# Image attention with fp16 values, split exponentials and products one pair behind

## The chip, the cores and the metric

One core of a Trainium2 chip. The metric is the device time of one execution in microseconds (us), the median of several runs.

## What is computed

The program is a chain of two attention-and-feed-forward layers. The change touches one stage of the second layer, the cross attention of text on image, cut here to what matters:

```python
def bitnet_linear(x, W, b):
    qW = sign(W) * (abs(W) > 0.5 * w_scale)
    qx = clip(round(x / i_scale), -128, 127)
    return einsum('...i,oi->...o', qx, qW) * (w_scale * i_scale) + b

for Wa, ba in ((W_att0, b_att0), (W_att1, b_att1)):
    kv = bitnet_linear(image_embeds, Wa, ba)
    k = concatenate([kv, kv], axis=-1)
    scores = einsum('bse,bpe->bsp', fused, k) / sqrt(e)
    attn = softmax(scores, axis=-1)
    fused = fused + 0.1 * einsum('bsp,bpe->bse', attn, k)
```

There are 16 images, 64 text rows each, 1601 image positions and 128 channels. The quantised image embeddings are whole numbers up to 128 in size. The kernel therefore attends with them directly and applies the weights of `W_att` to queries before and to sums after.

## The kernel before

The stages run one after another, each in a block with one program per engine. `xattn1` (L1517) makes the second layer's cross attention: `vision` quantises the image data in three levels, the last of which leaves the whole numbers twice in SBUF, as `k.Q3` (bf16, channels on partitions) and as `k.V` (fp32, positions on partitions, 13 blocks of 128; PE transposes at L1198, ACT writes at L1226 and L1228). `text_queries` follows, then `image_attention` (L1292) twice, and `quantised_ffn`.

`image_attention` works on eight pairs of images (`PAIRS`). The 64 queries of each image of a pair fill one half of the 128 partitions. PE first multiplies the text by the weights (L1322), and DVE splits the result in three bf16 parts `U` (`split_queries`, L1400 to L1408). Then for each pair:

- `scores` (L1326 to L1336), PE: 24 matmuls, three parts times two images times four banks, into PSUM banks 0 to 3. It waits for the exponential of the pair before (`e_done`).
- DVE: one maximum over all 1601 columns (L1419), its product with the scale (L1421).
- ACT: one exponential over 1601 columns into `PR` (L1384) that also sums each row; the sum is read out by an instruction of its own (ACTIVATION_READ_ACCUMULATOR). Then four copies (L1391).
- `sums` (L1338 to L1360), PE: 13 fp32 transposes in four groups (L1346) into banks 4, 5, 6 and again 4, each group copied by ACT to `PT` (fp32); then 26 fp32 products with `PT` held stationary and `V` moving (L1356), into bank 7.
- `normalise` (L1412), DVE: reciprocal of the row sum and the scaled result into `O` (L1415).

PE issues in the order scores(p+1), transposes(p), values(p). At the end PE transposes `O` (L1369), DVE copies it (L1428), PE multiplies by `qattC` (L1374), and DVE adds the result to `FU` (L1431, L1432). All order between the engines is by semaphores written out by hand, and each engine runs its own list in order. No DMA is issued in this stage.

## Time and profile before

| what | value |
|---|---|
| median of 3 runs | 1080.01 us (1079.73 to 1080.28) |
| the profiled execution | 1079.87 us, its span 1078.1 us |
| PE matmul busy | 828.6 us (77%) |
| PE weight loads busy | 522.6 us (48%) |
| DVE busy | 698.9 us (65%) |
| ACT busy | 533.1 us (49%) |
| POOL busy | 315.8 us (29%) |
| mean granted clock of PE | 0.815 of full speed |

Engines: PE is TensorE (PEld its weight loads), DVE VectorE, ACT ScalarE, POOL GpSimd. A row of a timeline gives the start and the length in us, the engine, the line and operation, output<-inputs, shape and count, and in brackets the idle time before it with what ended it. Neighbouring instructions of one line are merged to one row, whose length runs to the end of the last. fp32 matmuls show as two records each. A row of busy time by stretch gives start and end of the stretch, its length, the busy time (and number of instructions) of PE, PEld, DVE, ACT and POOL, the clock granted to PE as a share of 2.4 GHz (0.50 is 1.2 GHz), the DMA share and GB/s.

### The profile page before, as it was taken

To read this page: it belongs to the slowest core of one execution; us is meant where nothing else is said; L and a number is where in the kernel's file an instruction comes from. 1 tells how busy PE (TensorE), PEld (TensorE's weight loads), DVE (VectorE), ACT (ScalarE), POOL (GpSimd) and SP (SyncE) were. 2 spreads that over 40 slices of the span, in tenths; PEclk is the share of its full clock that TensorE was granted. 3 is DMA by queue.
4 is the path that set the end of the run, shared out by engine and by line. 5 is a ranking of instruction groups with operands and counts; after the bars stand their busy time and mean duration, and the time that the engine had idled before them with its cause. 6 is when DMAs were issued, how large, how long until landed. Compare 5 with 4: busy or idle time off the path is not lost. (4 is left out here: it accounts for less than half of the span.)

```text
span 1078.1 us, 24051 instructions
## 1 busy us (share of the span) xinstructions
PE 828.6 (77%) x9741; PEld 522.6 (48%) x9744; DVE 698.9 (65%) x1081; ACT 533.1 (49%) x886; POOL 315.8 (29%) x367
## 2 busy tenths in 40 slices
PE   4579999999999999969785715355669879645697
PEld 1236666656656565532364301113528658423486
DVE  4467777777777777644366459898753343455996
ACT  2237667676666767722300039795625335233343
POOL 5765544444444541000640012223300000000910
PEclk9559999999999999966965755555569989866698
DMA  7322323322322112000000067000000000032000
GB/s 218 94 70 71 86 73 85 82 73 71 93 72 71 48 48 48 3 1 0 1 2 1 0 162 203 0 0 1 0 0 2 1 2 2 1 132 105 1 2 21
DMA packets 17824, 52.39 MB, mean 49 GB/s; under 512 B 4667, under 2 KB 7355, under 8 KB 17083
## 3 DMA queue, kind: packets, MB, share of 16 engines
q1 hardware_dynamic: 17723, 50.95, 17.4%
q8 instruction: 75, 1.23, 0.5%
q14 instruction: 26, 0.21, 0.1%
HBM read 30.70 MB, written 0.52 MB: 29 GB/s over the span
## 5 line engine op out<-in xcount | busy, mean ns | idle before, releaser
L447 DVE TENSOR_REDUCE MP<-PS 128x2 f32<-128x800 f32 (+1 forms) x256 | 244.0, 989 | 105.4 <-PE PS L303 104.7
L405 ACT ACTIVATE PB<-PS 128x512 f32<-128x512 f32 (+1 forms) x416 | 225.6, 594 | 126.7 <-PE PS L270 126.0
L270 PE MATMUL PS<-QD,KX 128*128 128x256 f16 (+1 forms) x832 | 131.8, 277 | 2.0 <-ACT PB L405 0.6
L284 PE MATMUL PS<-PB,VX 128*32 128x192 f32 (+1 forms) x1664 | 110.5, 338 | 0.7 <-ACT PB L405 0.7
L303 PE MATMUL PS<-KX,QC 32*64 32x400 f16 (+1 forms) x1024 | 83.4, 362 | 13.5 <-DVE MP L447 8.6
L519 POOL CAST K<-KF 128x512 f16<-128x512 f32 x64 | 33.1, 518 | 182.2 <-ACT KF L413 181.6
L1078 POOL PARTITION_ALL_REDUCE gall<-gmax x6 | 2.1, 358 | 271.4 <-DVE gmax L1071 188.2
L270 PEld LDWEIGHTS PS<-QD,KX 128*128 128x128 f16 (+1 forms) x832 | 65.4, 99 | 31.6 <-ACT PB L405 8.3
L1149 DVE TENSOR_REDUCE AM<-VS (+1 forms) x32 | 58.2, 1820 | 8.8 <-ACT VS L1220 8.0
L1213 ACT CAST Q<-QI 96x1089 bf16<-96x1089 int8 (+1 forms) x32 | 35.0, 1100 | 56.3 <-DVE QI L1144 55.3
L521 POOL TENSOR_TENSOR K<-KF,K 128x512 f16<-128x512 f32 x64 | 60.6, 947 | 5.1
L288 PE MATMUL PS<-PB,VX 128*32 128x64 f32 (+1 forms) x1664 | 61.5, 219 | 0.0
L288 PEld LDWEIGHTS PS<-PB,VX 128*32 128x32 f32 (+1 forms) x1664 | 54.3, 110 | 13.6
L284 PEld LDWEIGHTS PS<-PB,VX 128*32 128x32 f32 (+1 forms) x1664 | 33.1, 108 | 46.4 <-issue 23.9
L1144 DVE TENSOR_SCALAR QI<-VS,rsc 128x1601 int8 (+3 forms) x48 | 54.2, 1132 | 1.4 <-POOL Q L1178 1.4
L1220 ACT ACTIVATE VS<-PS,pack_all,osc 128x1601 f32 (+1 forms) x32 | 53.8, 1681 | 2.0 <-PE PS L1193 1.9
L1193 PE MATMUL PS<-Q,qd2v 96*128 96x512 bf16 x64 | 24.0, 533 | 38.7 <-POOL Q L1178 19.5
L1391 ACT COPY PT<-PS 128x512 f32<-128x512 f32 x64 | 27.4, 515 | 49.9 <-PE PS L1346 49.9
L512 POOL TENSOR_TENSOR CL<-CT,CH 96x1601 f16<-96x1601 f32 x16 | 51.6, 3228 | 1.3
L303 PEld LDWEIGHTS PS<-KX,QC 32*64 32x64 f16 x1024 | 23.8, 104 | 58.0 <-DVE MP L447 30.3
L1419 DVE TENSOR_REDUCE mxa<-PS 128x1 f32<-128x1601 f32 x16 | 29.2, 1825 | 30.5 <-PE PS L1334 30.5
L1356 PE MATMUL PS<-VS,PT 128*64 128x128 f32 (+1 forms) x832 | 49.0, 275 | 0.0
(312 smaller groups left out, 1743.6 us busy)
## 6 DMA issues: line engine op xcount, KB each, us to landing
KX<-K SPq DMA_DIRECT2D x192, 100.1 KB, 2.4
CT<-in_ctxT SPq DMA_DIRECT2D x16, 600.4 KB, 4.4
VS<-in_ctxT SPq DMA_DIRECT2D x16, 600.4 KB, 5.0
W<-in_W1T SPq DMA_DIRECT2D x1, 2048.0 KB, 9.8
W<-in_W2T SPq DMA_DIRECT2D x1, 2048.0 KB, 13.3
pack_early<-in_pack_early SPq DMA_DIRECT2D x1, 1613.5 KB
raw<-in_pack_raw SPq DMA_DIRECT2D x1, 1152.0 KB, 12.0
lists<-in_lists SPq DMA_DIRECT2D x1, 1024.0 KB, 4.6
```

The source lines that it names most:

```text
L270: last = nc.tensor.matmul(PS[0:rows_of(c), 4 + half, 256 * (j % 2):256 * (j % 2) + 256], KX[b % 3][:, j, c * P:c * P + rows_of(c)], QD[b % ...
L284: nc.tensor.matmul(PO[32 * j:32 * j + 32, 0:192], VX[b % 3][0:kv, at:at + 32], pb[0:kv, 256 * j:256 * j + 192], start=(c == 0), stop=(c == ...
L288: last = nc.tensor.matmul(PO[32 * j:32 * j + 32, 192:256], VX[b % 3][0:kv, at:at + 32], pb[0:kv, 256 * j + 192:256 * j + 256], start=False ...
L303: last = nc.tensor.matmul(PS[64 * half:64 * half + 64, 2 * (i % 2) + r, 0:w], QC[own, b, 2 * jp + half, :], KX[b % 3][own, 2 * jp + half, ...
L405: nc.scalar.activation(PB[(b2 + c) % 3][0:kv, BANK * half:BANK * half + BANK], PS[0:kv, 4 + half, :], ACT.Exp, scale=scale).then_inc(exp_d ...
L447: nc.vector.tensor_reduce(k.MP[:, 4 * jp + 2 * hp:4 * jp + 2 * hp + 2, n], PS[:, 2 * (i % 2):2 * (i % 2) + 2, 0:KPIECES4[n][1]], AX.X, ALU ...
L512: nc.gpsimd.tensor_tensor(CL[b % 2][:, :], CT[b % 2][:, :], CH[b % 2][:, :], ALU.subtract).then_inc(split_done, 1)
L521: nc.gpsimd.tensor_tensor(K2[b % 2][:, o:o + w], KF[:, o:o + w], K1[b % 2][:, o:o + w], ALU.subtract).then_inc(k2_done, 1)
L1144: nc.vector.tensor_scalar(QI[j][0:rows, :], src, k.rsc[0:rows, level:level + 1], None, ALU.mult).then_inc(qi_ready, 1)
L1149: nc.vector.tensor_reduce(k.AM2[:, bass.ds(level * B + b, 1)], V[:, bass.ds(b, 1), 0:KV].rearrange("p b n -> p (b n)"), AX.X, ALU.max, app ...
L1220: nc.scalar.activation(V[:, bass.ds(b, 1), 0:KV].rearrange("p b n -> p (b n)"), src, ACT.Identity, bias=bias, scale=k.osc[:, level:level + 1],
L1356: last = nc.tensor.matmul(ps[half_of(b), 7, 0:P], PT[0:kv, c * P + 64 * (b % 2):c * P + 64 * (b % 2) + 64], k.V[0:kv, b, c * P:(c + 1) * P ...
```

## The change

- **Values as fp16.** ACT writes the whole numbers in fp16 (`V16`, the first half of `V`'s space). The second half (`spare`) now holds two tiles `PR` for the exponentials, two tiles `PT` and the tile `DG`.
- **Exponentials in two fp16 parts.** ACT copies each group of transposes to fp16 (high), DVE subtracts this copy from the fp32 value in PSUM and writes the rest as fp16 (low). The exponentials are made 1024 times as large (`LN_1024` in the bias).
- **Products turned round.** For each image and block the 128x128 values are stationary, and high and low part of the image's 64 queries (128 columns) move. Result: channels on partitions, so the transposes of `O` go. `collect` on DVE adds the two halves.
- **Maximum and exponential in two pieces** of 1024 and 577 columns; scores of the next pair wait for the pieces one by one.
- **Order.** PE issues scores(p+1), transposes(p), values(p-1). DVE's order is largest(p+1), collect(p-2), low(p); ACT's is high(p), exponentials(p+1).
- **Division at the end.** DVE makes diagonal tiles of the reciprocal sums, PE multiplies ones by them, and DVE multiplies the output by this in two halves.

The core of the diff, its added lines (what they replace stands in the function above):

```diff
+LN_1024 = 6.931471805599453
...
+        PR = [k.spare[:, KV * i:KV * i + KV] for i in range(2)]
...
+        pieces = [(0, 2 * BANK), (2 * BANK, KV - 2 * BANK)]
+        scored = ps[:, 0:4, :].rearrange("p a n -> p (a n)")
         def half_of(b):
...
                 def scores(p):
...
+                        if p >= 1 and n % 2 == 0:
+                            pe.wait_ge(e_done, 2 * (p - 1) + n // 2 + 1)
                         for term in range(3):
                             for b in (2 * p, 2 * p + 1):
                                 last = nc.tensor.matmul(ps[half_of(b), n, 0:w], U[term][:, b * T:(b + 1) * T],
...
+                        if n % 2 == 1:
+                            last.then_inc(sc_full, 1)
+                def turn(p):
                     for gi, (c0, m, bank) in enumerate(groups):
+                        if gi == 0:
+                            pe.wait_ge(e_done, 2 * p + 1)
+                        if gi == 2:
+                            pe.wait_ge(e_done, 2 * p + 2)
...
+                        before = 4 * p + 1 if gi == 3 else 4 * (p - 1) + (4 if gi == 0 else gi + 1)
+                        if before > 0:
+                            pe.wait_ge(high_done, before)
+                            pe.wait_ge(low_done, before)
                         for c in range(c0, c0 + m):
...
+                                                       PR[p % 2][:, c * P:c * P + rows_of(c)], k.ident[:, :])
...
+                def values(p):
+                    pe.wait_ge(high_done, 4 * p + 4)
+                    pe.wait_ge(low_done, 4 * p + 4)
...
+                    for i in range(2):
+                        for c in range(NC):
...
+                            last = nc.tensor.matmul(ps[:, 7, i * P:(i + 1) * P],
+                                                    k.V16[0:kv, 2 * p + i, c * P:(c + 1) * P],
+                                                    PT[p % 2][0:kv, c, i, :, :], start=(c == 0), stop=(c == NC - 1))
...
+                    turn(p)
+                    if p >= 1:
+                        values(p - 1)
+                values(PAIRS - 1)
+                pe.wait_ge(diag_ready, 1)
...
+                    nc.tensor.matmul(ps[:, 2 + half, :], k.ones[:, :],
+                                     DG[:, 4 * half:4 * half + 4, :].rearrange("p g q -> p (g q)"), start=True,
+                                     stop=True)
+                for half in range(2):
+                    pe.wait_ge(o_read, PAIRS // 2 * (half + 1))
+                    nc.tensor.matmul(ps[:, half, :], k.qattC[a][:, :], OT[:, half * BANK:(half + 1) * BANK],
+                                     start=True, stop=True).then_inc(out_full, 1)
             @block.scalar
             def _(act):
+                def exponentials(p):
+                    for i, (o, w) in enumerate(pieces):
+                        if i == 0:
+                            act.wait_ge(max_ready, p + 1)
+                            if p >= 2:
+                                act.wait_ge(t_full, 4 * (p - 1))
+                        nc.scalar.activation(PR[p % 2][:, o:o + w], scored[:, o:o + w], ACT.Exp,
+                                             bias=nmx[:, p:p + 1], scale=sc[:, 0:1],
+                                             accum_out=den[:, i, p:p + 1]).then_inc(e_done, 1)
+                def high(p):
                     for gi, (c0, m, bank) in enumerate(groups):
...
+                        if p >= 2 and gi == 0:
+                            act.wait_ge(o_full, p - 1)
...
+                        nc.scalar.copy(PT[p % 2][0:rows, c0:c0 + m, :, 0, :],
+                                       ps[0:rows, bank, 0:m * P].rearrange("p (c b q) -> p c b q", c=m, b=2)).then_inc(
+                                           high_done, 1)
+                exponentials(0)
+                for p in range(PAIRS):
+                    high(p)
+                    if p + 1 < PAIRS:
+                        exponentials(p + 1)
             @block.vector
             def _(vec):
...
                 def split_queries(half):
...
+                def largest(p):
+                    for i, (o, w) in enumerate(pieces):
+                        vec.wait_ge(sc_full, 2 * p + i + 1)
+                        v.done(nc.vector.tensor_reduce(mx[:, i:i + 1], scored[:, o:o + w], AX.X, ALU.max))
+                    v.settle()
+                    v.step(nc.vector.tensor_reduce(mx[:, 0:1], mx[:, :], AX.X, ALU.max, negate=True))
+                    nc.vector.tensor_scalar(nmx[:, p:p + 1], mx[:, 0:1], sc[:, 0:1], LN_1024, ALU.mult,
+                                            ALU.add).then_inc(max_ready, 1)
+                    vec.wait_ge(max_ready, p + 1)
+                def low(p):
+                    for gi, (c0, m, bank) in enumerate(groups):
+                        vec.wait_ge(high_done, 4 * p + gi + 1)
+                        rows = rows_of(c0 + m - 1)
+                        part = PT[p % 2][0:rows, c0:c0 + m, :, :, :]
+                        nc.vector.tensor_tensor(part[:, :, :, 1, :],
+                                                ps[0:rows, bank, 0:m * P].rearrange("p (c b q) -> p c b q", c=m, b=2),
+                                                part[:, :, :, 0, :], ALU.subtract).then_inc(low_done, 1)
+                def collect(p):
+                    vec.wait_ge(o_full, p + 1)
+                    parts = ps[:, 7, 0:2 * P].rearrange("p (b h q) -> p b h q", b=2, h=2)
+                    to = OT[:, 2 * p * T:2 * (p + 1) * T].rearrange("p (b q) -> p b q", b=2)
+                    v.step(nc.vector.tensor_copy(to, parts[:, :, 0, :]))
+                    nc.vector.tensor_tensor(to, to, parts[:, :, 1, :], ALU.add).then_inc(o_read, 1)
...
+                largest(0)
+                split_queries(1)
...
+                    if p + 1 < PAIRS:
+                        largest(p + 1)
+                    if p >= 2:
+                        collect(p - 2)
+                    low(p)
+                vec.wait_ge(e_done, 2 * PAIRS)
+                v.step(nc.vector.tensor_tensor(dsum[:, :], den[:, 0, :], den[:, 1, :], ALU.add))
+                v.step(nc.vector.reciprocal(rden[:, :], dsum[:, :]))
+                nc.vector.tensor_tensor(DG, k.ident.unsqueeze(1).broadcast_to([P, PAIRS, P]),
+                                        rden[:, :].unsqueeze(2).broadcast_to([P, PAIRS, P]),
+                                        ALU.mult).then_inc(diag_ready, 1)
+                collect(PAIRS - 2)
+                collect(PAIRS - 1)
+                for half in range(2):
+                    cols = slice(half * BANK, (half + 1) * BANK)
+                    vec.wait_ge(out_full, half + 1)
+                    v.step(nc.vector.tensor_copy(OT[:, cols], ps[:, 2 + half, :]))
+                    v.step(nc.vector.tensor_tensor(OT[:, cols], ps[:, half, :], OT[:, cols], ALU.mult))
+                    v.step(nc.vector.tensor_scalar(OT[:, cols], OT[:, cols], sc[:, 1:2], k.b_att[a], ALU.mult, ALU.add))
+                    v.step(nc.vector.scalar_tensor_tensor(k.FU[:, cols], OT[:, cols], 0.1, k.FU[:, cols], ALU.mult,
+                                                          ALU.add))
...
+            k.V16 = flat_v[:, 0:B * SLOT // 2].bitcast(F16).rearrange("p (b n) -> p b n", b=B)
+            k.spare = flat_v[:, B * SLOT // 2:]
```

## Rows read from the trace of the kernel before

**Rows 1.** Busy time by stretch (columns: see above), the two image attentions.
```profile
789.50:863.20 73.70, 63.63 (x728) 48.10 (x728) 29.01 (x45) 28.47 (x49) 0.00 (x0) 0.91 0.01 1
863.20:934.90 71.70, 61.50 (x728) 47.36 (x728) 29.01 (x45) 27.19 (x48) 0.00 (x0) 0.95 0.01 1
```
**Rows 2.** Timeline, one pair of images: start, length, engine, line (first attention).
```profile
813.01 1.66 PE L1346 MATMUL PS<-pack_all,PRB 128*128 128x128 f32 x13
...
813.12 1.82 DVE L1419 TENSOR_REDUCE mxa<-PS 128x1 f32<-128x1601 f32 x1 [1.49 <-PE PS L1334]
...
813.71 1.71 ACT L1391 COPY PT<-PS 128x512 f32<-128x512 f32 x4 [3.25 <-PE PS L1346]
...
814.61 3.06 PE L1356 MATMUL PS<-VS,PT 128*64 128x128 f32 x52
...
815.30 1.71 ACT L1384 ACTIVATE PRB<-PS,nmx,sca 128x1601 f32<-128x1601 f32 x1
...
816.88 0.21 ACT L1384 ACTIVATION_READ_ACCUMULATOR PRB<-PS,nmx,sca 128x1 f32 x1
...
817.50 2.22 PE L1334 MATMUL PS<-Q,U 128*64 128x512 bf16 x24
...
819.65 1.66 PE L1346 MATMUL PS<-pack_all,PRB 128*128 128x128 f32 x13
```
**Rows 3.** Waits within the two attentions: total us, times, longest us.
```profile
ACT PT L1391 <- PE PS L1346: 49.9, 16, 4.3
...
DVE mxa L1419 <- PE PS L1334: 30.5, 16, 4.3
```
**Rows 4.** Timeline of PE, expert layer, 12 products from first to last.
```profile
1040.34 0.22 PE L1716 MATMUL PS<-W2H,HH 128*128 128x128 f16 x1
...
1040.95 0.22 PE L1716 MATMUL PS<-W2H,HL 128*128 128x128 f16 x1
```
**Rows 5.** Timeline, single passes of DVE and ACT in other places.
```profile
441.83 0.29 DVE L499 TENSOR_TENSOR XNT<-PS,rden 128x128 f32<-128x128 f32 x1
...
788.19 1.20 ACT L1271 ACTIVATE FU<-PS,pack_all,osc 128x1024 f32<-128x1024 f32 x1 [4.02 <-PE PS L1263]
...
792.75 0.69 DVE L1405 TENSOR_TENSOR XNT<-PS,U 128x512 f32<-128x512 f32 x1
...
793.48 0.43 DVE L1406 CAST U<-XNT 128x512 bf16<-128x512 f32 x1
```
**Rows 6.** Timeline, end of the first attention.
```profile
850.76 1.66 PE L1346 MATMUL PS<-pack_all,PRB 128*128 128x128 f32 x13
...
855.66 0.35 DVE L1415 TENSOR_SCALAR XN<-PS,rdn 128x128 f32<-128x128 f32 x1
...
861.88 1.23 DVE L1432 SCALAR_TENSOR_TENSOR FU<-XNT,FU 128x1024 f32<-128x1024 f32 x1
```
**Rows 7.** Busy time by stretch: vision level, attention, end of the last loop.
```profile
750.00:770.00 20.00, 17.05 (x120) 12.81 (x120) 18.58 (x19) 14.60 (x19) 9.50 (x9) 0.50 0.00 0
820.00:850.00 30.00, 30.00 (x408) 25.54 (x408) 11.74 (x18) 16.67 (x29) 0.00 (x0) 1.00 0.01 2
1068.50:1072.00 3.50, 1.66 (x35) 1.57 (x33) 1.82 (x6) 0.00 (x0) 0.00 (x0) 0.99 0.00 0
1072.00:1073.50 1.50, 1.24 (x13) 0.98 (x10) 0.73 (x2) 0.00 (x0) 0.00 (x0) 0.50 0.00 0
```
**Rows 8.** Timeline of PE: scores at both clocks, products at half clock.
```profile
794.69 4.22 PE L1334 MATMUL PS<-Q,U 128*64 128x512 bf16 x24 [1.07 <-DVE U L1407]
...
868.42 2.24 PE L1334 MATMUL PS<-Q,U 128*64 128x512 bf16 x24 [1.12 <-DVE U L1407]
...
874.58 3.58 PE L1334 MATMUL PS<-Q,U 128*64 128x512 bf16 x24 [3.92 <-ACT PRB L1384]
...
1072.40 0.31 PE L1730 MATMUL PS<-YH,PUT 128*128 128x128 f16 x1
...
1072.93 0.31 PE L1730 MATMUL PS<-YL,PUT 128*128 128x128 f16 x1
```

More of the change, by code:

```diff
@@ L1225, in collect @@
                             whole, m = (NC - 1) * P, rows_of(NC - 1)
-                            nc.scalar.copy(V[:, bass.ds(b, 1), 0:whole].rearrange("p b n -> p (b n)"),
+                            nc.scalar.copy(k.V16[:, bass.ds(b, 1), 0:whole].rearrange("p b n -> p (b n)"),
                                            turned[:, 0:whole])
-                            nc.scalar.copy(V[0:m, bass.ds(b, 1), whole:SLOT].rearrange("p b n -> p (b n)"),
+                            nc.scalar.copy(k.V16[0:m, bass.ds(b, 1), whole:SLOT].rearrange("p b n -> p (b n)"),
                                            turned[0:m, whole:SLOT]).then_inc(v_ready, 1)
@@ L1349, in sums @@
                     if p >= 1:
                         pe.wait_ge(o_read, p)
-                    for gi, (c0, m, bank) in enumerate(groups):
-                        pe.wait_ge(t_copied, 4 * p + gi + 1)
-                        for c in range(c0, c0 + m):
+                    for i in range(2):
+                        for c in range(NC):
                             kv = rows_of(c)
-                            for b in (2 * p, 2 * p + 1):
-                                last = nc.tensor.matmul(ps[half_of(b), 7, 0:P],
-                                                        PT[0:kv, c * P + 64 * (b % 2):c * P + 64 * (b % 2) + 64],
-                                                        k.V[0:kv, b, c * P:(c + 1) * P],
-                                                        start=(c == 0), stop=(c == NC - 1))
+                            last = nc.tensor.matmul(ps[:, 7, i * P:(i + 1) * P],
+                                                    k.V16[0:kv, 2 * p + i, c * P:(c + 1) * P],
+                                                    PT[p % 2][0:kv, c, i, :, :], start=(c == 0), stop=(c == NC - 1))
@@ L1365, in _ @@
                         scores(p + 1)
-                    sums(p)
-                pe.wait_ge(o_read, PAIRS)
-                for t in range(NT):
-                    last = nc.tensor.transpose(ps[:, 2 + t // 4, (t % 4) * P:(t % 4 + 1) * P], O[:, t, :],
-                                               k.ident[:, :])
-                last.then_inc(ot_full, 1)
-                pe.wait_ge(ot_ready, 1)
-                for half in range(2):
-                    last = nc.tensor.matmul(ps[:, half, :], k.qattC[a][:, :], OT[:, half * BANK:(half + 1) * BANK],
-                                            start=True, stop=True)
@@ L1378, in _ @@
             @block.scalar
             def _(act):
-                for p in range(PAIRS):
-                    act.wait_ge(max_ready, p + 1)
-                    if p >= 1:
-                        act.wait_ge(t_full, 4 * p)
-                    nc.scalar.activation(PR[:, :], ps[:, 0:4, :].rearrange("p a n -> p (a n)")[:, 0:KV], ACT.Exp,
-                                         bias=nmx[:, p:p + 1], scale=sc[:, 0:1], accum_out=den[:, p:p + 1]).then_inc(e_done, 1)
+                def exponentials(p):
[7 more added lines that the diff above has]
+                                             accum_out=den[:, i, p:p + 1]).then_inc(e_done, 1)
@@ L1386, in _ @@
+                def high(p):
                     for gi, (c0, m, bank) in enumerate(groups):
                         act.wait_ge(t_full, 4 * p + gi + 1)
-                        if p >= 1:
-                            act.wait_ge(o_full, p)
+                        if p >= 2 and gi == 0:
+                            act.wait_ge(o_full, p - 1)
                         rows = rows_of(c0 + m - 1)
-                        nc.scalar.copy(PT[0:rows, c0 * P:(c0 + m) * P], ps[0:rows, bank, 0:m * P]).then_inc(t_copied, 1)
+                        nc.scalar.copy(PT[p % 2][0:rows, c0:c0 + m, :, 0, :],
+                                       ps[0:rows, bank, 0:m * P].rearrange("p (c b q) -> p c b q", c=m, b=2)).then_inc(
+                                           high_done, 1)
@@ L1398, in _ @@
                 v.step(nc.vector.tensor_scalar(sc[:, 0:1], sc[:, 1:2], C ** -0.5, None, ALU.mult))
-                out = ps[:, 0:2, :].rearrange("p a n -> p (a n)")
                 def split_queries(half):
```

44 lines of the change are left out of this document (11 added, 33 removed).

## The prediction

> **What bounds the kernel now.** I first read the busy shares over the two image attentions, the only stage whose code runs differently in time. They take 73.7 and 71.7 us of the 1078.1 us span, and TensorE (PE) is busy for 63.6 and 61.5 us of that [rows 1]. Next the timeline of one pair of images [rows 2]: PE transposes the exponentials of pair 1 at 813.01, sums values from 814.61, runs the scores of the next pair from 817.50, and starts the next transposes at 819.65. One pair is thus 6.64 us: transposes 1.60, values 2.89, scores 2.15, with no gap. The first seven transposes of an attention are six such steps. The waits say the same from the other side: VectorE (DVE) and ScalarE (ACT) spend their idle time waiting for PE [rows 3]. Before the change PE is the bound in the middle; only the first scores and the end are chains of single steps.
>
> **Values on PE.** Removed per pair: 26 fp32 products, 2.89 us. Added: 26 products of 128x128 fp16 weights with 128 columns. Twelve such products of the expert layer start 0.61 us apart from first to twelfth, 55.5 ns each [rows 4]; 26 x 0.0555 = 1.44 us. PE's own work per pair falls to 1.60 + 1.44 + 2.15 = 5.19 us. If nothing else changed, this would give 1.45 us x 16 = 23 us. The Trainium skill, "TensorE: Matmul & The Clock Gate", section on the back-to-back issue gap, gives about 81 ns for such a product with its weight load; by that rule the values would take 2.1 us and the forecast would rise by about 7 us. The row is of the same shape and form, so I use the row.
>
> **The new chain through VectorE.** What decides is the order in which each engine gets its work. Scores of pair p+1 are finished at a moment that I call S, and PE then begins the transposes of pair p. The fourth group shares a PSUM bank with the first, and now waits until DVE has subtracted the first group (low_done), not only until ACT has copied it. In DVE's queue that subtraction stands behind the maximum of p+1 and behind collect(p-2).
> Prices: a reduce of 1601 columns takes 1.82 us [rows 2], a subtraction of 16-bit from PSUM values of 512 columns 0.69 [rows 5]; both fit one column per 1/0.96 ns plus 0.157 us. So 1024 columns take 1.22, 577 take 0.76, and 128 take 0.29, as the row of L499 does [rows 5].
> DVE: the first two banks of scores are full 0.66 us before S (0.775 us of scores are left, 0.11 us until DVE sees them). Piece one lasts to S+0.56, piece two to S+1.35, the small reduce and the bias 0.38 to S+1.73, collect (two of 0.29 and their gaps) 0.65 to S+2.38, and the first subtraction to S+3.10. PE has finished three groups at S+1.48 and stands idle for about 1.7 us.
> Then PE's fourth group runs from S+3.16 and is out at 3.43, ACT copies it from 3.49 and is free at 3.64. The exponentials of p+1 are queued behind this copy on ACT. Piece one is 1.20 us (a 128x1024 pass with bias and scale, row of L1271), and with the accumulator read 1.28 [rows 2, 5]: it ends at S+4.92. Values of p-1 run beside it, 3.28 to 4.73. Scores of p+2 start at 4.97 and take 2.15. The next S is S+7.12, against 6.64 before: +0.48 us per pair, though PE has 1.45 us less to do. ACT is not the bound (1.6 us of copies and 2.2 of exponentials in 7.1), nor is the second exponential piece: it ends at S+5.8, before banks 2 and 3 are wanted at S+6.3.
>
> **Fill and first pairs, at zero extra clock cost.** The maximum in two pieces and scores released by half an exponential bring the first transposes forward: the maximum by 0.4 us where the first scores run at full clock and by 0.9 where they run at half (1.22 us of it lie beside scores, 0.16 are added by the second instruction), the release by 0.5 (1.28 against 1.79 us), on average 1.1 per attention. Pair 1 has no collect (7.12 - 0.65 = 6.47 us); pair 0 has none either, and its banks fill earlier against S, since its scores run at half clock (6.0 us). Together that is 0.8 less than before. Four full steps follow: +1.9.
>
> **The end.** From the seventh transposes (846.2, which is 4.6 before the eighth at 850.76: values and transposes) the old kernel needs 16.9 us to 863.1. The last 7.6 us of it, from the last scaling at 855.5, are transposes, a copy, two products and two DVE passes of 1024 columns [rows 6]. The new one: the last transposes wait for DVE at S+4.9; the subtractions of the last pair run to 8.7; then DVE makes the diagonal tile (reduce of the sums 0.4, one pass of 1024 columns 1.22) before collect(6), 10.9; and PE's values(7) wait for that collect, 11.0 to 12.5. Ones-product 1.7, two output products 0.86 each, and DVE's four passes of 512 columns twice, 2.65 each, end at 20.6. That is +3.7 us per attention. The 1024-column pass that the diagonal needs is no gain over the transposes it replaces.
> The V16 write of ACT in the last vision level is the same passes with narrower output, 0 (if narrower writes cost more, they hide beside DVE, busy 18.6 of 20 us in that level against ACT's 14.6 [rows 7]). No DMA is moved, and the old tiles PRB and PT only change place.
> Sum at full clock: 2 x (-1.1 - 0.8 + 1.9 + 3.7) = +7.4 us.
>
> **What the new idle time does to PE's clock.** This I expect to cost more. Between 820 and 850 us PE is busy throughout and the granted clock is 1.00. In the last loop of the kernel PE was busy for 1.66 us of a stretch of 3.5, in 128-column fp16 products after a wait for DVE, and then the clock fell to 0.50 [rows 7]. The new loop has this pattern in every pair: 1.7 us idle and short dense runs of the same products. Transposes may not help either: from 750 to 770 us PE was 85% busy with transposes and the clock stayed at 0.50 [rows 7]. The Trainium skill, "TensorE: Matmul & The Clock Gate", Part 4 on PE-mode transposes, says that they do not count as activity for the full clock; by that rule, 3.3 of the 7.1 us of a pair are as good as idle. The trace's bf16 transposes agree; for fp32 ones no row tells.
> Price from rows at either level: scores take 4.22 us at half clock, 2.24 at full, and 3.6 when the clock comes back under way [rows 8], so +1.4 where one pass is caught, 2.0 where all of it is. Values at half clock are 26 x 0.106 = 2.76 us (products of L1730, five in 0.53 us [rows 8]), +1.3 less 0.2 of slack. A half clock makes PE dense again and brings the clock back, so it will alternate. Of the 14 score passes that follow such a wait I take about ten as caught at 1.4: +14. From below nothing is lost, from above 14 x 2.0 = +28.
>
> **Rivals.**
> 1. Chain and falling clock (my forecast): +7 + 14 = +21; range of the case +11 to +33. Chance 0.52.
> 2. The chain alone, clock kept at 1.00: +4 to +11, 1087. For it: PE still has 5.2 us of work in 7.1, and the 1.12 us that PE waits at 868 does not lower the clock of the scores behind it [rows 8]. Against: rows 7. Chance 0.26.
> 3. Faster: the DVE queue does not hold PE up. Place: the wait of the fourth transposes. It needs DVE's path (S-0.66 to S+3.10) to be shorter: the break-even point is about 0.6 us less per pair; if reduces and subtractions ran at half their price (as a 512-column cast from SBUF, 0.43 against 0.69, does) the path shrinks by 1.3 us, copies, exponentials and scores set 5.9 us a pair, and the time is about 1087 - 2 x 5 x 1.2 = 1075. Against: every PSUM read of DVE [rows 2, 5] costs full price, also the one with a 16-bit operand. Chance 0.13.
> 4. No change: gains of the fill and a partly shorter chain balance the end, within 2 us of 1080. Chance 0.05. The remaining 0.04 is a clock at half nearly throughout, above 1112.
> That the change does not do what it says: values could fail to reach 55 ns a product. At 81 to 100 ns values end at S+5.4 to S+5.9, after the exponential, and each pair is 0.5 to 1 us longer; this lies in the range of case 1.
>
> **Numbers.** The profiled execution took 1079.87 us (span 1078.1 and 1.8 around it), 0.1 under the median of 1080.01; what follows is counted from it. Forecast 1079.9 + 7.4 + 14 = 1101. The range 1083 to 1112 takes in case 2 and all but the upper end of case 1, 0.8 together. A measurement of this kernel tells about 0.2% (2.2 us) from no change. Faster 0.13, same 0.05, slower 0.82.
>
> **What would show it.** In the changed profile: PE idle about 1.7 us before the fourth transposes of each pair, released by DVE's subtraction; DVE's largest piece one at 1.22 us and piece two at 0.76; 26 values within 1.45 us where the clock is 1.00; the granted clock of the attentions well under the present 0.91 and 0.95, near 0.75; attentions of about 84 and 82 us. I am wrong if the fourth transposes are not released by DVE, if pairs are under 6.6 us, or, for the larger part, if the clock stays at 1.00 between fill and end.

## The result and the profile after

The changed kernel takes 1089.87 us (median of four runs, 1088.14 to 1090.44) against 1079.87 before (1079.67 to 1080.28): ratio 1.0091, 95% interval 1.0074 to 1.0108, so about 10 us slower. The direction of the change and the place and size of the new wait are as forecast; what was forecast for the clock, +14 us, came out at a quarter of that. The profiled execution took 1090.37 us (span 1088.5, 0.5 above the median).

Busy time by stretch, changed kernel: first the two attentions (from the start of the projection products to the last scaling pass), then their inner loops. Columns as in [rows 1]: length, PE, PE weight loads, DVE, ACT, POOL, granted clock.
```profile
789.43:867.73 78.30, 56.09 (x516) 37.57 (x516) 51.04 (x101) 31.96 (x65) 0.00 (x0) 0.89 0.00 1
867.73:945.12 77.39, 54.58 (x516) 37.02 (x516) 51.06 (x102) 30.68 (x64) 0.00 (x0) 0.92 0.00 1
812.30:852.30 40.00, 30.78 (x362) 23.93 (x358) 27.92 (x59) 22.20 (x47) 0.00 (x0) 1.00 0.01 1
889.70:929.70 40.00, 30.68 (x362) 23.80 (x354) 27.92 (x59) 22.21 (x47) 0.00 (x0) 1.00 0.00 1
```
Against [rows 1] PE is busy for 7 us less in each attention, and yet each lasts longer. From the projection products to the last pass the old attentions take 73.2 us (789.87 to 863.11) and 71.2 (863.65 to 934.80), the new ones 78.3 and 76.8 (868.29 to 945.12), which with 0.02 more between them is +10.7; the span of the profiled execution grew by 10.4. In the loops PE stands idle for a quarter of the time and the clock is 1.00 all the same.

Timeline of one pair in the second attention, changed kernel (start, length, engine, line; in brackets the idle time before it and what ended it):
```profile
895.67 1.89 DVE L1449 TENSOR_REDUCE mxa<-PS 128x1 f32<-128x1024 f32 x2 [2.13 <-PE PS L1348]
...
896.32 1.53 PE L1366 MATMUL PS<-pack_all,VS 128*128 128x128 f32 x12
...
897.60 0.16 DVE L1451 TENSOR_REDUCE mxa<-mxa 128x1 f32<-128x2 f32 x1
897.79 0.21 DVE L1452 TENSOR_SCALAR nmx<-mxa,sca 128x1 f32<-128x1 f32 x1
898.04 0.29 DVE L1469 COPY XNT<-PS 128x128 f32<-128x128 f32 x1
...
898.57 2.07 DVE L1461 TENSOR_TENSOR VS<-PS,VS 128x512 f16<-128x512 f32 x4
...
899.40 0.30 PE L1366 MATMUL PS<-pack_all,VS 128*65 128x128 f32 x1 [1.55 <-DVE VS L1461]
...
899.53 1.62 PE L1378 MATMUL PS<-VS 128*128 128x128 f16 x26
899.73 0.26 ACT L1419 CAST VS<-PS 65x128 f16<-65x128 f32 x1 [1.16 <-PE PS L1366]
899.89 1.20 ACT L1409 ACTIVATE VS<-PS,nmx,sca 128x1024 f32<-128x1024 f32 x1
...
901.33 2.24 PE L1348 MATMUL PS<-Q,U 128*64 128x512 bf16 x24 [0.18 <-ACT VS L1409]
...
903.50 1.53 PE L1366 MATMUL PS<-pack_all,VS 128*128 128x128 f32 x12
```
Read from S = 896.32, where the scores are finished and the transposes begin. DVE does maxima, small maximum, bias and the collection in a row, then the first subtraction; PE waits 1.55 us for it and issues the fourth transposes at S+3.08. They release the fourth copy, the copy the exponential (S+3.57), the exponential the next scores, and the next transposes come at S+7.18 (7.10 from 917.69 to 924.79). In [rows 2] the same step took 6.64 without a gap. The 26 values products end 1.62 us after the first began, the pace of [rows 4].

The waits say it from the other side. Changed kernel, both attentions: who waited for whom, us in total, times, longest.
```profile
ACT VS L1419 <- PE PS L1366: 48.1, 30, 3.7
DVE mxa L1449 <- PE PS L1348: 35.6, 19, 3.4
...
PE PS L1366 <- DVE VS L1461: 19.2, 15, 1.6
```
The first two answer to [rows 3]; the third is new: 15 waits of PE for DVE, 19.2 us, more than the 14.5 us of PE work that the change removed. Of the last stretch of an attention the timeline of the second shows this:
```profile
924.79 1.53 PE L1366 MATMUL PS<-pack_all,VS 128*128 128x128 f32 x12
...
933.45 1.23 DVE L1484 TENSOR_TENSOR VS<-pack_all,rdn 128x1024 f32<-128x1024 f32 x1
934.60 0.28 DVE L1469 COPY XNT<-PS 128x128 f32<-128x128 f32 x1
...
935.35 1.62 PE L1378 MATMUL PS<-VS 128*128 128x128 f16 x26 [1.73 <-DVE XNT L1470]
...
944.43 0.69 DVE L1495 SCALAR_TENSOR_TENSOR FU<-XNT,FU 128x512 f32<-128x512 f32 x1
```
From the seventh transposes to the end are 20.3 us, 16.9 before. The diagonal's pass stands ahead of a collection for which PE waits 1.73 us. And here are passes of scores in the changed kernel, the first two of them caught, which means that they ran wholly or partly at half clock:
```profile
808.91 3.68 PE L1348 MATMUL PS<-Q,U 128*64 128x512 bf16 x24 [1.54 <-ACT VS L1409]
...
873.10 4.01 PE L1348 MATMUL PS<-Q,U 128*64 128x512 bf16 x24 [1.06 <-DVE U L1443]
...
887.57 2.24 PE L1348 MATMUL PS<-Q,U 128*64 128x512 bf16 x24 [1.55 <-ACT VS L1409]
```
The first row is the third pass of scores of the first attention, the second the first pass of the second attention. At full clock both take 2.24: the third pass does in the second attention (887.57), the first pass did in the kernel before [rows 8]. So the two cost 1.4 and 1.8 us, both at the start of an attention.

### The profile page after: what moved, and what is told of

Read it like the earlier page. It is cut to its first block and busy times, and to the rows that moved or that the text cites. A ratio compares the mean times of both kernels' runs of the same rounds, so it can differ in the third digit from the quotient of the medians.

```text
span 1088.5 us, 23365 instructions
## 1 busy us (share of the span) xinstructions
PE 813.9 (75%) x9317; PEld 501.9 (46%) x9320; DVE 743.1 (68%) x1193; ACT 540.0 (50%) x918; POOL 315.4 (29%) x367
## 5 line engine op out<-in xcount | busy, mean ns | idle before, releaser
L1449 DVE TENSOR_REDUCE mxa<-PS 128x1 f32<-128x1024 f32 (+1 forms) x32 | 30.6, 988 | 35.6 <-PE PS L1348 35.6
L1419 ACT CAST VS<-PS 128x512 f16<-128x512 f32 x64 | 29.2, 511 | 48.1 <-PE PS L1366 48.1
L1348 PE MATMUL PS<-Q,U 128*64 128x512 bf16 (+1 forms) x384 | 44.0, 387 | 11.4 <-ACT VS L1409 8.7
## 6 DMA issues: line engine op xcount, KB each, us to landing
W<-in_W1T SPq DMA_DIRECT2D x1, 2048.0 KB, 10.4
```

What stands on the lines that cost most here:

```text
L1348: last = nc.tensor.matmul(ps[half_of(b), n, 0:w], U[term][:, b * T:(b + 1) * T], k.Q3[:, b, o:o + w], start=(term == 0), stop=(term == 2))
```

## The experiments

Each time is a median, unless one execution is named, and each ratio is against the kernel before, measured alongside (medians 1079.9 to 1080.2 of 9 to 19 executions). A pair is timed from the start of its transposes to the start of the next ones, in one profiled execution. The third pair of each attention takes 0.1 us more than those behind it (7.18 or 7.19 for 7.10 in the changed kernel) and is compared only with its like.

**1. The collection ahead of the maxima.** The edit moves 0.58 us of DVE work to where DVE waits for PE anyway.
```
-                    if p + 1 < PAIRS:
-                        largest(p + 1)
                     if p >= 2:
                         collect(p - 2)
+                    if p + 1 < PAIRS:
+                        largest(p + 1)
                     low(p)
```


> The changed kernel with collect(p-2) moved ahead of largest(p+1) in VectorE's list, nothing else. Theory (the path scores, maximum, collect, subtraction of group one, fourth transposes, copy, exponential, scores sets the pair): the two collect passes, 0.62 us, leave the path and fall into the 2.1 us in which VectorE waits for scores. The fourth transposes start 0.62 us earlier, a pair takes 6.45 us instead of 7.10, for the five steps per attention that have a collect: 2 x 5 x 0.65 = 6.5 us less, 1083.5 us. Rival (clock at half or PE's own work sets the time): under 1 us of change, 1089 to 1090 us.

Measured 1083.30 us, ratio 1.0046 (1.0029 to 1.0063). The pair takes 6.57 us (898.25 to 904.82; 6.45 expected) and PE's wait is 1.03 instead of 1.55: what is taken off DVE's queue ahead of the first subtraction comes off the pair.

**2. The first subtraction ahead of the small maximum too.**
```
                         v.done(nc.vector.tensor_reduce(mx[:, i:i + 1], scored[:, o:o + w], AX.X, ALU.max))
+                    if p >= 1:
+                        low(p - 1, 0, 1)
                     v.settle()
...
-                def low(p):
-                    for gi, (c0, m, bank) in enumerate(groups):
+                def low(p, first=0, end=4):
+                    for gi, (c0, m, bank) in list(enumerate(groups))[first:end]:
...
-                    low(p)
+                    low(p, 1 if p + 1 < PAIRS else 0)
```


> As the run with collect first, and the subtraction of group one is put between the second reduce and the small reduce of the maximum. Theory: group one's copy is there by then, so the path is shorter by another 0.40 us (small reduce and bias) per pair, while the maximum comes 0.72 us later, which is still before ACT has copied the fourth group. Pairs of 6.0 to 6.1 us, seven of them per attention gain: 2 x 7 x 0.4 = 5.5 us below the run with collect first, about 1078 us. Rival (the maximum, not the subtraction, is what ACT waits for): no gain against the run with collect first, or a loss of up to 2 x 7 x 0.7 = 10 us.

Measured 1076.14 us (10 runs), ratio 0.9968 (0.9955 to 0.9981). Timeline of PE in this version:
```profile
897.66 1.53 PE L1366 MATMUL PS<-pack_all,VS 128*128 128x128 f32 x12
899.81 0.29 PE L1366 MATMUL PS<-pack_all,VS 128*65 128x128 f32 x1 [0.62 <-DVE VS L1463]
...
903.83 1.53 PE L1366 MATMUL PS<-pack_all,VS 128*128 128x128 f32 x12
```
The wait is 0.62, the pair 6.17. The order of one engine's queue was worth 13.7 us in the medians, with the same instructions, and turns the change from slower into faster than before. The steps of the profiles account for 10.3 of it (0.93 us in five steps of each attention, 0.4 and 0.1 in its first two pairs); the rest was not traced, and the profiled execution of this version (1080.06) is the slowest of its ten.

**3. No subtractions at all.** This kernel leaves out the low halves of the exponentials (GpSimd sets them to zero once); everything else is as in the changed kernel, with the collection again behind the maxima.
```
-                            pe.wait_ge(low_done, before)
...
-                    pe.wait_ge(low_done, 4 * p + 4)
+                    if p == 0:
+                        pe.wait_ge(low_done, 2)
...
-                    low(p)
```


> The changed kernel without the subtractions: the low halves of both PT tiles are set to zero once by GpSimd, and no wait on low_done is left in the loop. It leaves out the low parts of the exponentials; PE and ACT do the same work as before. Theory: the fourth transposes then wait for ACT's copy of group one alone, which is ready before PE has done group three; a pair is 5.8 us (copies to S+2.3, exponential to 3.6, scores 2.15). Seven steps of 1.3 us and 4.8 less in each attention's end: 2 x (6 x 1.3 + about 3) = 20 us less, 1068 to 1072 us. Rival (PE's clock falls when it idles, so a shorter VectorE path only shortens idle time partly): 1080 or more.

Measured 1076.57 us (10 runs, 1071.72 to 1084.62), a miss, since 1068 to 1072 was expected: the pair is still 6.20 us. Its timeline:
```profile
903.32 0.29 DVE L1476 TENSOR_TENSOR XNT<-XNT,PS 128x128 f32<-128x128 f32 x1
...
903.75 0.95 PE L1378 MATMUL PS<-VS 128*128 128x128 f16 x14 [0.82 <-ACT VS L1419]
```
The row names ACT's copy, but those that values(p-1) needs were done a pair ago. The collection ends at 903.61, 0.14 before the products. The next run asks which it is.

**4. No subtractions, and the collection first** (the edit of 1 on top of 3).


> The kernel without the subtractions (the low halves zeroed once), now with the collection of pair p-2 ahead of the maxima of pair p+1. Without the subtractions alone a pair still took 6.20 us. Theory: there the values products waited for the late collection (collection ends 903.61, products start 903.75, PE idle 0.82), which stands behind the maxima and the bias. With the collection ahead of the maxima the values products follow the transposes at once, and the next scores wait for the exponential of piece one: it starts after the fourth copy at S+2.46, ends S+3.68, scores S+3.8, next transposes S+5.97. A pair takes 5.95 to 6.0 us, PE idle before values under 0.1, and the time falls by 12 x 0.22 = 2.6 us and some 1 us at the end, from 1076.6 to about 1073. Rival: the wait of 0.82 us is for the copies (as the row names ACT) and stays: pair 6.2, time 1076.5.

Measured 1069.97 us, ratio 0.9898 (0.9875 to 0.9921). The pair is 5.82 us and the idle time before values is gone (transposes at 892.35, values at 893.84). So it was the late collection: taking the costliest instructions off DVE's queue uncovered a second wait for the same queue. The medians fell by 6.6 us where 3.6 were expected. In the profiled executions, which differ by 4.9 us, the attentions are 5.2 shorter: four pairs of each by 0.38 (3.0 together), the step after them by 0.3 (0.6), and the start of the second attention, whose first scores took 2.24 instead of 4.22 us, by 1.6. The rest of the difference of the medians was not traced.

**5. ACT: the exponential ahead of the fourth copy**, on top of 2.
```
-                    high(p)
-                    if p + 1 < PAIRS:
-                        exponentials(p + 1)
+                    high(p, 0, 3)
+                    if p + 1 < PAIRS:
+                        exponentials(p + 1, 0, 1)
+                    high(p, 3, 4)
+                    if p + 1 < PAIRS:
+                        exponentials(p + 1, 1, 2)
```


> The kernel with the collection first and the first subtraction ahead of the small maximum (6.16 us a pair, 1076.1), and on ACT the exponential of piece one ahead of the copy of the fourth group. Theory: the bias is ready at S+2.31, the exponential starts at S+2.35 in place of S+2.65, and the next scores then wait for the values products (end S+3.75) instead of the exponential: S+3.78, next transposes S+5.93. Pair 5.93, 12 x 0.23 = 2.8 us less: about 1073.3. Rival: the fourth copy comes 1.2 us later, the fourth subtraction and piece two of the exponential with it, and the second half of the scores waits for piece two (ends S+4.9 against S+4.85 needed): gain under 1 us, 1075.5.

Measured 1076.50 us (12 runs), no gain over 1076.14: a miss (1073.3 was expected). The pair did fall, to 6.01 us (5.93 expected), but the last transposes of each attention then wait 0.35 us for DVE, and in the profiled runs the two attentions together are no shorter (144.2 against 144.0 us), because here the third scores were caught at half clock in both (3.91 and 3.92 us) and in run 2 in one only (3.90, and 2.24). One profile of each shows this; that it holds for the medians is not shown.

**6. The short block first, and the collection ahead of the diagonal**, on top of 5. The group that shares a bank with the last one is now the block of 65 columns. As that block is the end of the 1601 columns, the first group now waits for both pieces of the exponential.
```
-  groups = [(0, 4, 4), (4, 4, 5), (8, 4, 6), (12, 1, 4)]
+  groups = [(12, 1, 4), (0, 4, 5), (4, 4, 6), (8, 4, 4)]
...
                         if gi == 0:
-                            pe.wait_ge(e_done, 2 * p + 1)
-                        if gi == 2:
                             pe.wait_ge(e_done, 2 * p + 2)
...
+                collect(PAIRS - 2)
                 nc.vector.tensor_tensor(DG, k.ident.unsqueeze(1).broadcast_to([P, PAIRS, P]),
...
-                collect(PAIRS - 2)
                 collect(PAIRS - 1)
```


> The former with two edits more. The block of 65 columns is transposed first, so that the last group, which shares its bank, waits for a short copy and a short subtraction (0.26 and about 0.25 us) and not for those of 512 columns; and at the end the collection of the seventh pair stands ahead of the diagonal. Theory: the last group's transposes start at S+1.56 instead of S+2.15, values end at S+3.5, the exponential of piece one runs S+2.0 to S+3.2, next scores S+3.55, next transposes S+5.72: pair 5.75, 12 x 0.18 = 2.2 us less, and at each end 1.73 us of waiting before the last values products falls to some 0.6: 2.2 us less. About 1069. Rival: DVE with 5.4 us of work a pair becomes the bound of the loop: pair 5.95, 1071.

Measured 1070.02 us, ratio 0.9907 (0.9884 to 0.9930). The pair is 5.78 us (814.33 to 820.11) with 0.39 of waiting, so PE is again nearly the bound. The wait at the end fell from 1.73 to 1.23, where 0.6 was expected. Part of the gain is the clock's: the first three passes of scores of both attentions take 20.1 us together in this profile and 21.4 in that of run 5.

**7. Values in the same pair** (nothing one pair behind), from the changed kernel.
```
                     turn(p)
-                    if p >= 1:
-                        values(p - 1)
-                values(PAIRS - 1)
+                    values(p)
...
-                    if p >= 2:
-                        collect(p - 2)
+                    if p >= 1:
+                        collect(p - 1)
...
-                collect(PAIRS - 2)
```


> The changed kernel with the values products of pair p right behind the transposes of pair p (nothing one pair behind), the collection of p-1 in the place of that of p-2. Theory: the values products now wait for the fourth subtraction of their own pair, which ends at S+4.3: values S+4.4 to S+5.86, next scores S+5.9, next transposes S+8.05. A pair takes 8.0 to 8.1 us against 7.10, 6 or 7 times 0.95 per attention, and 1.5 us less at each end, since the last pair needs no second collection: 12 x 0.95 - 3 = +8 to +11, so 1098 to 1101; the clock stays at 1.00 in the loop although PE idles 2.8 us a pair. Rival (the assumption of my forecast on the clock): with idle of 2.8 us a pair the clock falls in the loop and scores take up to 3.6 us: 1110 or more.

Measured 1111.78 us, ratio 1.0295 (1.0263 to 1.0326). My theory (1098 to 1101) fell and the rival (1110 or more) held: at full clock the pair is 8.15 us (901.78 to 909.93), as worked out, but the clock did fall in the loop. PE's timeline in the first attention:
```profile
834.68 0.29 PE L1366 MATMUL PS<-pack_all,VS 128*65 128x128 f32 x1 [1.55 <-DVE VS L1459]
836.02 2.93 PE L1378 MATMUL PS<-VS 128*128 128x128 f16 x26 [1.05 <-DVE VS L1459]
838.88 2.49 PE L1348 MATMUL PS<-Q,U 128*64 128x512 bf16 x24
```
Values take 2.93 instead of 1.62 here, and in other pairs scores 3.43; such a pair lasts about 9.75 us. Seven pairs of this profile are of that length.

**8. The first subtraction done twice**, from the changed kernel: 0.68 us more on the suspected chain.
```
+                        for twice in range(2 if gi == 0 else 1):
...
                                 part[:, :, :, 0, :], ALU.subtract)
```


> The changed kernel with the subtraction of the first group done twice (DVE, 0.68 us more, ahead of the semaphore that the fourth transposes wait for). Theory: the first subtraction stands on the chain of every pair: the wait of PE grows from 1.55 to about 2.25 us, the pair from 7.10 to 7.8 us, 14 times 0.70 = 9.8 us and one more at each end: +11, 1101, if the clock stays at 1.00. With values one pair behind PE then idles 2.25 us of 7.8, between the 1.55 of 7.10 at which the clock held and the 2.60 of 8.15 at which it fell; if it falls, the passes of the scores and of the values take up to 1.3 us longer each in some pairs: 1105 to 1112. Rival (the subtraction is beside the chain): under +2, 1091.

Measured 1108.23 us, ratio 1.0242 (1.0205 to 1.0278), in the range given for a falling clock. PE's timeline:
```profile
831.94 0.29 PE L1366 MATMUL PS<-pack_all,VS 128*65 128x128 f32 x1 [2.27 <-DVE VS L1462]
832.07 2.13 PE L1378 MATMUL PS<-VS 128*128 128x128 f16 x26
834.13 3.34 PE L1348 MATMUL PS<-Q,U 128*64 128x512 bf16 x24
837.40 1.53 PE L1366 MATMUL PS<-pack_all,VS 128*128 128x128 f32 x12
```
PE's wait grew by 0.72, as the chain demands, and so did the pair: the third from 7.19 to 7.91 (820.23 to 828.14), a later one at full clock from 7.10 to 7.83 (837.40 to 845.23). The one in between, in the fence, lasts 9.26, the one after 845.23 lasts 9.27: every second pair loses 1.4 us, 0.5 in values and 1.1 in scores, less a short wait that it covers. That is what the forecast described, one doubled subtraction away from the kernel it was made for.

**9. Do transposes hold the clock?** At the end of the changed kernel, 96 fp32 transposes, some 10 us in which PE waits for DVE, and 160 bf16 transposes.
```
+                for i in range(96):
+                    last = nc.tensor.transpose(ps[:, i % 4, 0:P], k.X[:, i % NT, :], k.ident[:, :])
...
+                pe.wait_ge(k.v.sem, steps)
+                for i in range(160):
+                    last = nc.tensor.transpose(turned[:, (i % 8) * P:(i % 8 + 1) * P], k.ident16[:, :], k.ident16[:, :])
```


> The changed kernel with a stretch put before the output is stored: 96 fp32 transposes of 128x128 back to back, then about 10 us in which PE waits for VectorE, then 160 bf16 transposes back to back. If fp32 transposes count as activity for PE's clock, the granted clock is 1.00 in most of the first stretch (96 x 0.123 = 12 us); if they do not, as my prediction took it, it stays at 0.50 (96 x about 0.25 = 24 us). The bf16 transposes are expected at 0.50 throughout, as in the vision level, 160 x 0.11 = 17 us.

One execution, 1122.92 us (the probe's own time is in it). Timeline of PE, and busy time by stretch (the 0.89 holds idle time after the last fp32 transpose, which ended at 1095.11):
```profile
1084.44 10.67 PE L1908 MATMUL PS<-pack_all,X 128*128 128x128 f32 x96 [1.26 <-PEq L1749]
1105.21 11.75 PE L1912 MATMUL PS<-ident 128*128 128x128 bf16 x160 [10.10 <-DVE junk L1919]
```
```profile
1090.00:1094.00 4.00, 4.00 (x39) 4.00 (x38) 0.00 (x0) 0.00 (x0) 0.00 (x0) 1.00 0.02 4
1094.00:1098.00 4.00, 1.11 (x11) 0.88 (x9) 2.78 (x3) 0.00 (x0) 0.00 (x0) 0.89 0.00 0
1098.00:1105.00 7.00, 0.00 (x0) 0.00 (x0) 6.83 (x6) 0.00 (x0) 0.00 (x0) 0.50 0.00 0
1105.30:1108.00 2.70, 2.70 (x27) 2.70 (x28) 0.00 (x0) 0.00 (x0) 0.00 (x0) 0.50 0.00 0
...
1112.00:1116.50 4.50, 4.50 (x84) 4.50 (x82) 0.00 (x0) 0.00 (x0) 0.00 (x0) 1.00 0.02 4
```
The clock stays at 1.00 under 96 fp32 transposes, falls to 0.50 in the pause, and comes back to 1.00 under bf16 transposes alone, for which 0.50 throughout had been expected. So the fp32 transposes kept the full clock and the bf16 ones brought it back. Whether a transpose does so as strongly as a product of the same size was not measured.

**10. Filling the idle time at the start**, on top of 6: transposes of the identity into bank 7 that nobody reads.
```
+                def keep_busy(n):
+                    for _ in range(n):
+                        nc.tensor.transpose(ps[:, 7, 0:P], k.ident[:, :], k.ident[:, :])
...
+                keep_busy(4)
                 scores(0)
+                keep_busy(12)
...
                     turn(p)
+                    if p == 0:
+                        keep_busy(8)
```


> The fastest version so far (1070.0) with idle time of PE at the start of each attention filled by transposes of the identity into bank 7, whose results nobody reads: 4 ahead of the first scores, 12 behind them, 8 behind the transposes of the first pair. Theory: only the idle stretches of the start (2.6 us ahead of the second scores, 1.3 us ahead of the third) cost the clock, and fp32 transposes count for it like products: the second scores fall from about 3.8 us toward 2.24 and the third stay at 2.24. Up to 1.5 us less per attention, 1067 to 1068. Rival (transposes do not count): the second scores stay at 3.6 to 4 us, and the filling, which at half clock takes some 2.7 us where 2.6 are free, costs up to 1 us: 1070 to 1071.

Measured 1065.97 us, ratio 0.9863 (0.9839 to 0.9886), the fastest version: 24 us under the changed kernel and 14 under the one before. First and second scores of the first attention, this version:
```profile
792.24 2.61 PE L1348 MATMUL PS<-Q,U 128*64 128x512 bf16 x24 [0.21 <-DVE U L1452]
...
797.85 2.24 PE L1348 MATMUL PS<-Q,U 128*64 128x512 bf16 x24 [1.54 <-ACT VS L1415]
```
and in the version of 6:
```profile
792.80 4.06 PE L1348 MATMUL PS<-Q,U 128*64 128x512 bf16 x24 [1.07 <-DVE U L1444]
...
799.48 3.79 PE L1348 MATMUL PS<-Q,U 128*64 128x512 bf16 x24 [2.62 <-ACT VS L1407]
```
Even the four transposes ahead of the first scores pay: 4.06 fell to 2.61, which had not been expected. It is no accident of one profile: that pass took 3.92 to 4.22 us in all twelve profiles without filling, 2.61 and 2.58 in the two with it (runs 10 and 11). In the second attention both passes take 2.24, in the version of 6 they took 3.89 and 3.92.

**11. The same filling in the kernel before.**
```
+                keep_busy(4)
                 scores(0)
+                keep_busy(16)
```


> The kernel before the change, with the idle stretches of PE at the start of each attention filled by transposes of the identity into bank 7 that nobody reads: 4 ahead of the first scores, 16 behind them (1.1 and 3.9 us were idle there). It tells how much of the gain of the version with both repairs belongs to the filling alone. Theory: the filling gives the old kernel the same passes at full clock: the first scores 4.22 to about 2.6 in the first attention (the second attention has them at 2.24 already), the second scores 3.62 and 3.58 to 2.24, together 4.3 us less: 1075.5 to 1076.5, so the repaired version (1066.0) stays some 10 us ahead of the filled old one. Rival: the wait of 3.9 us is too long to be held, since the transposes cover it only at half clock, and the second scores keep 3.6 us: 1078 to 1080.

Measured 1077.63 us (12 runs), ratio 0.9976 (0.9963 to 0.9989): 2.3 us gained, half of what was expected. In the profiled run the second scores of the second attention fell from 3.58 to 2.24, but those of the first attention still take 3.23 us, and its output products, behind waits that the filling doesn't touch, 3.57 instead of 1.98. The version of 10 is 11.7 us ahead of it, so the gain is not the filling's alone.

**12. Maximum and exponential in one piece again**, from the changed kernel.
```
-  pieces = [(0, 2 * BANK), (2 * BANK, KV - 2 * BANK)]
+  pieces = [(0, KV)]
...
```
The waits for the second piece, the small maximum and the sum of two row sums go with it.

> The changed kernel with the maximum and the exponential each in one piece again (one reduction of 1601 columns, one exponential, no small maximum). Theory: the reduction starts at the end of the scores and not 0.66 before: bias S+2.2 for S+1.73, collection S+2.85, first subtraction to S+3.6, fourth transposes S+3.65, exponential S+4.35 to S+6.25, and the next scores wait for all of it: S+6.35, next transposes S+8.5. Pair 8.5 against 7.10, 14 x 1.4 = +19.6 at full clock, and PE idles 3.2 us a pair, so the clock falls as with the values in the same pair: another 10 to 20 us. 1110 to 1130. Rival (pieces bring nothing, since the wait for DVE hides them): 1090 to 1093.

One execution, 1112.39 us, in the range expected (1110 to 1130). The pair is 8.07 us at full clock (831.68 to 839.75; 8.5 expected) and about 9 where the clock falls. At full clock the pieces are worth 0.97 us a pair.

## Why the prediction was right and wrong

**Right: the chain through VectorE.** The fourth transposes are released by DVE's subtraction at S+3.08 (forecast 3.16), after 1.55 us of idle PE (1.7), and the pair lasts 7.10 (7.12). Runs 1, 2 and 8 move instructions out of that path or into it, and the pair follows by -0.53, another -0.40, and +0.73. The two reductions run 0.09 closer together than separate prices say; each of the other steps came within about 0.1 us of its price.

**Right: values on PE.** 26 products took 1.62 us from the first start to the last end, which is the pace of 55.5 ns of [rows 4] and not the 81 ns that the Trainium skill gives, "TensorE: Matmul & The Clock Gate", section on the back-to-back issue gap. By the 81 ns values would end at about S+5.4, behind the exponential, and each pair would be at least 0.5 us longer. They ended at S+4.8 (899.53 and 1.62), and the pairs last 7.10, the third of each attention 7.18.

**Right: fill, pairs and end at full clock.** The fill is the stretch from the projection products to the first transposes of an attention, the end that from the seventh transposes to the last pass. Forecast per attention -1.1, -0.8 + 1.9 and +3.7. Measured in the second attention: fill -1.3 besides the clock (15.2 us to the first transposes against 14.4, with 1.8 of half clock in the first scores and 0.3 in the second); from first to seventh transposes 41.3 against 39.8, +1.5 (forecast +1.1); end 20.3 against 16.9, +3.4. The first attention gives the same three figures, once the 1.4 of its caught pass is taken out. Both together are +7.2 (10.7 less the clock's 3.5) for a forecast of +7.4. That it is so near is in part luck: three small misses nearly cancel. And the clock's share is only the extra length of the passes; the wait behind a full first pass is longer (3.00 in run 1 against 2.62), so the split is good to some 0.4 us.

**Wrong: "of the 14 score passes that follow such a wait I take about ten as caught at 1.4: +14".** Here the term for the clock was mis-sized. Of those 14 passes one was caught, the third pass of the first attention, for 1.4 us. A first pass (1.8 us), which the forecast had not counted, and 0.3 in the second scores make it +3.5 in place of +14. None of this stands in the steady loop: from pair 2 on to the end of each loop the clock is 1.00, the sign that the prediction itself had named for being wrong in its larger part. Run 9's profile, the same attention code, shows the loop at full clock again, with both third passes and a first pass caught. The mechanism exists, and its price per catch was right (run 8: 1.4 us); the number of catches was not. It had been assumed, not worked out, and two readings led to it. The row of the last loop [rows 7] was taken as "this pattern", though PE was idle there for more than half the time and here for 1.7 us of 7.1. And "3.3 of the 7.1 us of a pair are as good as idle", because transposes were thought not to count. That rested on [rows 7], where the clock stayed at half under bf16 transposes, and on the Trainium skill, "TensorE: Matmul & The Clock Gate", Part 4 on PE-mode transpose, which says that the full clock doesn't engage for them. Run 9 shows otherwise for this kernel's transposes, fp32 and bf16, and the measurement decides; the trace lists them as MATMUL and does not tell whether they use the mode that the section describes. In the main, case 2 of the rivals, the chain alone at 4 to 11 us, is what happened.

**How near it lay.** With 0.7 us more of waiting in each pair (run 8) the forecast mechanism does set in, at 1108 us. The chance of 0.26 for the chain alone looks low, given that the one row in which the clock was full during a short wait spoke for it: 1.00 from 867.30 to 870.60, with 1.12 us of waiting and then scores at 2.24 [rows 8]. (The row at 794.69, with 1.07, tells nothing: the clock was at 0.50 before its wait too.) Why the vision level stays at 0.50 with PE 85% busy [rows 7] was not tried and stays open. Its bf16 transposes start 0.15 us apart (26 in 3.97 us at 750.22), those of run 9 came 0.10 apart while the clock was at 0.50 (27 in 2.70 us).

**Rival 3** was worked out at 5.9 us a pair and 1075 us from cheaper passes. The passes cost full price, but other orders of the queues reach nearly the same pair and about the same or a lower time: 6.17 us and 1076.1 in run 2, 5.78 and 1070.0 in run 6.

## What to carry over

When work moves to another engine, write down that engine's queue order up to the instruction that releases the bottleneck engine, and put everything that nobody waits for behind it: here that order was worth 13.7 us with the same instructions, more than the 10 us that the change lost. A falling clock should be priced as a count of catches times the price of one, with the count taken from the nearest row by length of wait and of the work around it; in these runs transposes kept the clock up and could fill a wait. After a wait is taken away, look in the next trace for a second one on the same queue, and where the releaser named had long been done, compare end times.

## What the runs showed of the hardware

- The granted clock stayed at 1.00 with PE waiting 1.55 us in each pair of 7.1, fell in every second pair with a wait of 2.27 in 7.9 (run 8), and in most pairs with 1.55 and 1.05 in 8.15 (run 7).
- Transposes, fp32 and bf16, kept or brought back the full clock (run 9: 1.00 under 96 in fp32; from 0.50 to 1.00 under 160 in bf16). An fp32 transpose of 128x128 took 0.111 us.
- A PSUM reduction of 1024 columns and one of 577 back to back took 1.89 us together (1.22 and 0.76 alone at 797.10 and 798.48).
- At the start of an attention the same pass may or may not be caught at half clock from one profiled run to the next (third scores 2.24 or 3.9 us), which makes about 1.7 us per attention. The first scores of the second attention were at 2.24 us in six and at 3.9 to 4.2 in five of the eleven profiles of the changed kernel and its versions without filling, behind nearly the same waits. Differences below that need medians.
